# Audio tower, four blocks: the first layernorm and split of each turn's clips moved from VectorE to GpSimd, one turn ahead

### What is the reference?

```python
def cross_attn(xcat):
    mu = jnp.mean(xcat, axis=-1, keepdims=True)
    var = jnp.mean(jnp.square(xcat - mu), axis=-1, keepdims=True)
    xn = (xcat - mu) * jax.lax.rsqrt(var + LN_EPS) * ln_g + ln_b
    x1, x2 = jnp.split(xn, 2, axis=0)
    q = x1 @ Wq.T + bq
    k = x2 @ Wk.T + bk
    v = x2 @ Wv.T + bv
    ...                      # 8 heads of 8, softmax(q k^T * scale) v
    return out @ Wo.T + bo
x_origin, x_emap, x_lbp = jnp.split(x, 3, axis=1)
out_oe = cross_attn(jnp.concatenate((x_origin, x_emap), axis=0))
out_ol = cross_attn(jnp.concatenate((x_origin, x_lbp), axis=0))
return out_oe + out_ol
```

### What was edited?

GpSimd does the layernorm and the split of both clips of the next turn (`next_clip`): its sums over 64 columns are made as a tree of additions, and every instruction waits for the one before it. It starts for a lane once the load of the next clip has landed; SyncE issues that load when TensorE has turned the last third of the lane's present parts. The parts are in a buffer of their own (`ahead`, 2304 f32 a partition); the clip as loaded (`x`) and the squares lie in the same bytes, which the parts overwrite at the end. TensorE transposes straight from `ahead` at the start of a turn, without a wait for VectorE or ScalarE; VectorE waits for `ahead_ready` in the stage `sparse`, since the remainder of the split is kept in `prod`. The first two clips are loaded and prepared during the setup, and TensorE and SyncE wait for them before the first turn. The last turn loads and prepares the first clips once more, which nobody reads.

```diff
...
-                self.x = sb(f"x_{n}", [P, 12, 64])[:, :, :]
+                ahead = sb(f"ahead_{n}", [P, 2304])
+                self.ahead = ahead[:, :].bitcast(BF16).rearrange("p (s t c) -> p s t c", s=3, t=12)
+                self.ahead_sq = ahead[:, 0:768].rearrange("p (t d) -> p t d", t=12)
+                self.x = ahead[:, 768:1536].rearrange("p (t d) -> p t d", t=12)
+                self.ahead_stat = sb(f"ahead_stat_{n}", [P, 4, 12])
...
-                self.parts = part(0, 2304, BF16).rearrange("p (t a d) -> p t a d", t=12, a=6)
-                self.normed12 = part(3072, 768).rearrange("p (t d) -> p t d", t=12)
-                self.sq = part(4864, 768).rearrange("p (t d) -> p t d", t=12)
-                self.cent = part(4096, 768).rearrange("p (t d) -> p t d", t=12)
+                self.parts = part(0, 768, BF16).rearrange("p (t a d) -> p t a d", t=NT, a=6)
+                self.sq = part(4864, 256).rearrange("p (t d) -> p t d", t=NT)
+                self.cent = part(4096, 256).rearrange("p (t d) -> p t d", t=NT)
...
+        ahead_left = prod[:, 192:960].rearrange("p (t d) -> p t d", t=12)
...
+            for L in lanes:
+                pe.wait_ge(*first_ahead.at(L.n))
...
             def turn_features(st, L, src):
...
-                pe.wait_ge(*part1_copied.at(st, n))
-                pe.wait_ge(*parts_ready.at(st, n))
+                if st != "tok":
+                    pe.wait_ge(*part1_copied.at(st, n))
+                    pe.wait_ge(*parts_ready.at(st, n))
...
                 for s in range(3):
                     for t in range(NT):
-                        mm = pe.transpose(ps[:, s * 512 + t * P:s * 512 + (t + 1) * P],
-                                          L.parts[:, src * NT + t, 2 * s:2 * s + 2, :].rearrange("p a d -> p (a d)"),
-                                          identb[:, :])
+                        two = L.ahead[:, s, src * NT + t, :] if st == "tok" else \
+                            L.parts[:, t, 2 * s:2 * s + 2, :].rearrange("p a d -> p (a d)")
+                        mm = pe.transpose(ps[:, s * 512 + t * P:s * 512 + (t + 1) * P], two, identb[:, :])
...
             def features(st, L, srcs=1):
...
-                act.wait_ge(*part1_ready.at(st, L.n))
-                T = srcs * NT
-                act.activation(L.parts[:, 0:T, 1:5:3, :], L.parts[:, 0:T, 0:1, :].broadcast_to([P, T, 2, 64]), ACT.Copy)\
-                    .then_inc(*part1_copied.inc(st, L.n))
-                yield
+                if st != "tok":
+                    act.wait_ge(*part1_ready.at(st, L.n))
+                    act.activation(L.parts[:, :, 1:5:3, :], L.parts[:, :, 0:1, :].broadcast_to([P, NT, 2, 64]), ACT.Copy)\
+                        .then_inc(*part1_copied.inc(st, L.n))
+                    yield
...
         def _(pool):
-            def rstd(st, L, tag, T):
+            def rstd(st, L, tag):
...
-                pool.tensor_tensor(L.stat[:, 3, 0:T], L.stat[:, 2, 0:T], minus_half[:, 0:T], ALU.pow)\
+                pool.tensor_tensor(L.stat[:, 3, 0:NT], L.stat[:, 2, 0:NT], minus_half[:, 0:NT], ALU.pow)\
...
+            def next_clip(L, taken, last):
+                x, sq, stat = L.x, L.ahead_sq, L.ahead_stat
+                def step(i):
+                    finish(pool, i, taken)
+                def wide(k):
+                    return stat[:, k, :].unsqueeze(2).broadcast_to([P, 12, 64])
+                def row(name):
+                    return W(name).unsqueeze(1).broadcast_to([P, 12, 64])
+                def token_sums(src):
+                    step(pool.tensor_tensor(sq[:, :, 0:32], src[:, :, 0:32], src[:, :, 32:64], ALU.add))
+                    for m in (16, 8, 4, 2):
+                        step(pool.tensor_tensor(sq[:, :, 0:m], sq[:, :, 0:m], sq[:, :, m:2 * m], ALU.add))
+                    step(pool.tensor_tensor(stat[:, 0, :].unsqueeze(2), sq[:, :, 0:1], sq[:, :, 1:2], ALU.add))
+                token_sums(x)
+                step(pool.tensor_scalar(stat[:, 1, :], stat[:, 0, :], 1.0 / DIM, None, ALU.mult))
+                step(pool.tensor_tensor(x, x, wide(1), ALU.subtract))
+                step(pool.tensor_tensor(sq, x, x, ALU.mult))
+                token_sums(sq)
+                step(pool.tensor_scalar(stat[:, 2, :], stat[:, 0, :], 1.0 / DIM, EPS, ALU.mult, ALU.add))
+                step(pool.tensor_tensor(stat[:, 3, :], stat[:, 2, :], minus_half[:, :], ALU.pow))
+                step(pool.tensor_tensor(x, x, wide(3), ALU.mult))
+                step(pool.tensor_tensor(x, x, row("t_g"), ALU.mult))
+                step(pool.tensor_tensor(x, x, row("t_b"), ALU.add))
+                pairs = [L.ahead[:, s, :, :].rearrange("p t (a d) -> p t a d", a=2) for s in range(3)]
+                for a in range(2):
+                    step(pool.tensor_copy(pairs[0][:, :, a, :], x))
+                step(pool.tensor_copy(pairs[2][:, :, 0, :], x))
+                step(pool.tensor_tensor(ahead_left, x, pairs[0][:, :, 0, :], ALU.subtract))
+                for a in range(2):
+                    step(pool.tensor_copy(pairs[1][:, :, a, :], ahead_left))
+                finish(pool, pool.tensor_tensor(pairs[2][:, :, 1, :], ahead_left, pairs[1][:, :, 0, :], ALU.subtract), last, L.n)
+            pool.wait_ge(loaded, 160)
+            pool.wait_ge(*set_v.at("half"))
+            pool.wait_ge(first_loaded, 32)
+            for L in lanes:
+                next_clip(L, first_step, first_ahead)
             def stage(st, L):
...
+                if st == "tok":
+                    pool.wait_ge(clip_loaded[L.n], 16)
+                    next_clip(L, p_step, ahead_ready)
+                    return
                 for tag in {"sparse": ["ln", "norm"], "causal": ["ln", "rms"], "ffn2": ["rms"], "ffn1": ["ln", "ln2"],
...
-                    rstd(st, L, tag, 12 if st == "tok" else NT)
+                    rstd(st, L, tag)
...
         def _(sp):
+            clip_in = x.rearrange("b (t p) d -> b p t d", p=P)
...
+            for L in lanes:
+                sp.dma_start(L.x, clip_in[L.n]).then_inc(first_loaded, 16)
...
-            clip_in = x.rearrange("b (t p) d -> b p t d", p=P)
...
-            def load(turn):
+            def load_next(turn):
                 for L in lanes:
+                    sp.wait_ge(*pair.filled("tok", L.n, "turn", 2))
...
-                for s in turn_sems + [stored, turn_done]:
+                for s in turn_sems + clip_loaded + [stored, turn_done]:
...
                 for e in go.values():
...
-            load(0)
+            for L in lanes:
+                sp.wait_ge(*first_ahead.at(L.n))
             with sp.Fori(0, TURNS - 1) as turn:
-                for L in lanes:
-                    sp.wait_ge(*clip_read.at(L.n))
-                    sp.sem_clear(clip_loaded[L.n])
-                load(turn + 1)
+                load_next(turn + 1)
...
+            load_next(0)
...
-            start(dve.tensor_tensor(bias_p[:, 2, :], left, bias_p[:, 1, :], ALU.subtract))
...
-            start(dve.memset(minus_half[:, :], -0.5), "all")
+            start(dve.tensor_tensor(bias_p[:, 2, :], left, bias_p[:, 1, :], ALU.subtract), "all")
...
                 if beta is not None:
...
-            def split_tokens(st, L, T=NT):
-                x32 = L.normed12 if T == 12 else L.normed[:, :, :]
+            def split_tokens(st, L):
+                T, x32 = NT, L.normed[:, :, :]
...
             def tok(L):
...
-                dve.wait_ge(clip_loaded[n], 16)
-                yield from layernorm("tok", L, "ln", L.x, 12, L.normed12, W("t_g"), W("t_b"))
-                dve.nop().then_inc(*clip_read.inc(n))
-                split_tokens("tok", L, 12)
-                yield
...
+                for other in lanes:
+                    dve.wait_ge(*ahead_ready.at(other.n))
...
```

More of the change, by code:

```diff
@@ L393, in audio_tower @@
         skew_done = semaphore("skew_done")
+        first_loaded = semaphore("first_loaded")
+        first_ahead = start_signal("first_ahead")
         scan_loaded = semaphore("scan_loaded")
@@ L404, in next_turn @@
             eng.sem_clear(go[name])
-        clip_read = signal("clip_read")
         v_step = signal("v_step")
@@ L409, in audio_tower @@
         p_step = signal("p_step")
+        first_step = start_signal("first_step")
         var_ready = signal("var_ready")
@@ L414, in audio_tower @@
         parts_ready = signal("parts_ready")
+        ahead_ready = signal("ahead_ready")
         roped = signal("roped")
@@ L1351, in _ @@
             start(dve.memset(bias_t, 0.0), "cleared")
+            start(dve.memset(minus_half[:, :], -0.5), "half")
             dve.wait_ge(loaded, 160)
```

### Where does the old version spend its time?

The page is one execution under the profiler, slowest core; times in us unless marked ns, Lnnn a source line. Parts: engine busy times, 40 slices in busy tenths (PEclk is TensorE's granted clock), DMA queues, the critical chain, the costliest instruction groups (busy, mean ns, idle before and its releaser), DMA issues.

```text
span 6329.2 us, 69905 instructions
## 1 busy us (share of the span) xinstructions
PE 4557.5 (72%) x26128; PEld 2105.6 (33%) x26240; DVE 3706.8 (59%) x9277; ACT 2194.9 (35%) x3839; POOL 262.5 (4%) x228
## 2 busy tenths in 40 slices
PE   2776867768667677676776777767777677876777
PEld 1233332333323333233332333333333333323243
DVE  6655556655666556665566555756457564575655
ACT  1523234232343334332343323423234242342423
POOL 0000000000000000000000000000000000000000
PEclk9977878778887788876887868878788787887878
DMA  4000000000000000000000000000000000000000
GB/s 82 1 1 1 1 8 1 1 1 1 8 1 1 1 1 8 1 1 1 1 8 1 1 1 1 8 1 1 1 1 8 1 1 1 1 3 1 1 1 2
DMA packets 48215, 24.46 MB, mean 4 GB/s; under 512 B 42347, under 2 KB 46699, under 8 KB 47723
## 3 DMA queue, kind: packets, MB, share of 16 engines
q1 hardware_dynamic: 47851, 19.66, 1.6%
HBM read 15.24 MB, written 4.42 MB: 3 GB/s over the span
## 4 chain that ended last, share of the span: by engine, by line
PE 64%; DVE 25%; ACT 5%; issue 4%; DMA 1%; POOL 1%; SPq 0%; DVEq 0%
PE pair L619 8%; PE pair L591 7%; PE heads_bank L642 7%; PE pair L436 4%; PE pair L435 4%; PE pair L437 4%; DVE mc_t L1482 3%; PE pair L524 3%; PE heads_bank L841 2%; PE pair L879 2%; PE pair L720 2%; PE heads_bank L961 2%; PE pair L760 2%; PE turned_bank L619 2%; DVE arena L1425 2%
## 5 line engine op out<-in xcount | busy, mean ns | idle before, releaser
L1482 DVE TENSOR_REDUCE mc_t<-pair 128x1 f32<-128x512 f32 (+3 forms) x1552 | 954.4, 659 | 373.8 <-PE pair L591 251.5
L1027 ACT ACTIVATE prob_t<-pair 128x512 f32<-128x512 f32 (+3 forms) x1528 | 800.4, 574 | 726.0 <-PE pair L619 396.2
L591 PE MATMUL pair<-arena 32*128 32x512 f32 (+3 forms) x3104 | 1008.8, 667 | 15.5 <-DVE prod L1842 14.6
L524 PE MATMUL pair<-identb,arena 128*128 128x128 bf16 x2304 | 266.4, 306 | 1014.9 <-ACT arena L1008 647.4
L619 PE MATMUL pair<-q_t,arena 32*128 32x512 f32 (+3 forms) x3056 | 944.3, 619 | 0.0
L524 PEld LDWEIGHTS pair<-identb,arena 128*128 128x128 bf16 x2304 | 229.4, 141 | 1042.9 <-ACT arena L1008 690.6
L1237 POOL TENSOR_TENSOR stat<-stat,minus_half 128x4 f32<-128x4 f32 (+1 forms) x224 | 262.3, 1173 | 6059.2 <-DVE stat L1427 5958.0
L1008 ACT ACTIVATE arena<-arena 128x512 bf16<-128x512 bf16 (+1 forms) x160 | 114.5, 716 | 1074.4 <-DVE arena L1440 1074.4
L642 PE MATMUL heads_bank<-prob_t,arena 128*9 128x512 f32 (+4 forms) x3584 | 455.3, 580 | 22.3 <-ACT prob_t L1027 16.8
L1621 DVE TENSOR_TENSOR arena<-arena,pair 128x1024 f32<-128x1024 f32 (+1 forms) x304 | 348.1, 1188 | 196.7 <-PE pair L760 195.4
L436 PE MATMUL pair<-xt,w_ab 128*128 128x512 bf16 (+2 forms) x1040 | 433.0, 416 | 15.2 <-issue 14.9
(11 more groups left out here) (330 smaller groups left out, 7073.6 us busy)
## 6 DMA issues: line engine op xcount, KB each, us to landing
x<-in_x SPq DMA_DIRECT2D x16, 384.0 KB, 4.7
prob_t<-in_split SPq DMA_DIRECT2D x6, 512.0 KB, 3.5
skew<-prob_t SPq DMA_DIRECT2D x1, 2264.0 KB, 26.4
whole<-in_whole SPq DMA_DIRECT2D x1, 2099.0 KB, 7.5
out<-rows SPq DMA_DIRECT2D x16, 128.0 KB, 2.0
scan_t<-skew SPq DMA_DIRECT2D x1, 1224.0 KB, 6.6
rope<-in_whole SPq DMA_DIRECT2D x8, 64.0 KB, 7.0
prob_t<-in_split SPq DMA_DIRECT2D x16, 32.0 KB, 3.3
```

Of the source, the lines that this page charges most:

```text
L524: mm = pe.transpose(ps[:, s * 512 + t * P:s * 512 + (t + 1) * P], L.parts[:, src * NT + t, 2 * s:2 * s + 2, :].rearrange("p a d -> p (a d) ...
L591: mm = pe.matmul(ps[:, 0:cols], q[strip(h), it * P:(it + 1) * P], k[strip(h), 0:cols], start=True, stop=st != "causal")
L1027: act.activation(pb, ps, ACT.Exp, scale=0.25 if st == "causal" else 1.0).then_inc(*pair.free(st, i, "e", jt, h))
L1482: dve.tensor_reduce(neg, ps, AX.X, ALU.max, negate=True).then_inc(*pair.free(st, i, "m", it, h))
```

### How fast was the old version?

| | before |
|---|---|
| time, median of 3 | 6338.24 us (6337.75 to 6338.91) |
| profiled execution | 6331.5 us, span 6329.2 us |
| granted TensorE clock, mean | 0.805 |
| PE busy | 4557.5 us (72%) |
| DVE busy | 3706.8 us (59%) |
| ACT busy | 2194.9 us (35%) |
| POOL busy | 262.5 us (4%), 228 instructions |
| chain that ended last | PE 64%, DVE 25%, ACT 5%, issue 4%, DMA 1%, POOL 1% |

### Did it help?

New time over old: 0.977, so faster.

| | before | after |
|---|---|---|
| time, median of 4 | 6338.57 us (6337.75 to 6339.44) | 6192.8 us (6192.31 to 6194.48) |
| ratio | | 0.977 (95% interval 0.9754 to 0.9787) |
| profiled execution | 6331.5 us | 6193.28 us |
| span | 6329.2 us | 6191.2 us |

A forecast was written before the change was run, and what follows sets the result against it. The prediction took one serial chain at each turn's start, VectorE preparing two clips alone, as the bound. Gain 141, less 8 for disturbance and 20 for setup, made 113 us less: 6225 us, range 6190 to 6268.

The forecast's parts named there:

- the projection starts 17.6 us earlier: At each turn's start, VectorE's 22 us leave the chain: projection near 893.1 instead of 910.7, 141 us in eight turns.
- 1 us per turn for disturbed VectorE operations: In the attention stage, GpSimd's moved work disturbs VectorE operations: 1 us charged per turn, 8 us in all.
- at the start the two engines get in each other's way, 20 us: In the setup, GpSimd's first clips beside VectorE's weight conversions lengthen that phase by up to 44 us; half charged, 20 us.
- The sum.: Whole kernel: 141 us gained, less 8 for disturbance and 20 for the setup: 113 us less, 6225 us.
- The way to a slower kernel,: In the turns, GpSimd needs 217 us against 155, 62 late, less 17.6 saved, eight times: about 6690 us.
- the 155 us forecast: In the attention stage, GpSimd can begin near 898, its next operations come after 1050 us: 155 us of room.

### Why was the prediction right, and where its sum was off?

The forecast was 6225 us in a range of 6190 to 6268; the kernel took 6192.8 us, against 6338.57 before: inside the range, but only 3 us above its lower end, with a gain of 146 us for 113 forecast. The main cause is the one that was forecast: some 22 us of VectorE work, in which TensorE had nothing to do, left the chain that opens every turn. A turn went from 778.1 to 757.7 us on average, 20.4 us less in each of the seven turns behind the first, and the first lost 5.1 us through the setup ahead of it. Seven times 20.4 less 5.1 is 137.7, of 138.0 us between the two traces' spans.

**It is the lead that pays, not the relief of VectorE.** With the same GpSimd work placed at the start of its own turn the kernel took 6528.56 us, 194 more than before, since GpSimd needs 51.3 us for what took VectorE 22. With the work a turn ahead those 51.3 us are covered by an attention stage that leaves GpSimd another 94 us idle. Whether VectorE itself, with the same lead, would have found room for its 22 us in that stage was not tried.

**Step "the projection starts 17.6 us earlier": too small, 20.4 measured.** The terms were 25.9 us from VectorE's first reduction to the first projection, less 7.3 us of transposes and 1 us of copies. The 72 transposes took 6.4 us from start to the first projection with the copies hidden beside them, and the projection came 19.1 us sooner. Another 1.3 us came with TensorE's clock, which the sum did not have: a stretch of the attention behind the old chain was granted 0.90 of the full clock, 3.4 us of it about half, and the same stretch 1.00 after the change, where TensorE starts its transposes as soon as the turn is released. Just ahead of these 3.4 us TensorE did alike in both kernels (busy 1.87 of 3.00 us before, 1.95 of 3.00 after), so the difference must lie further back. With GpSimd's work put back at the start of its own turn, which makes the opening long again, the same stretch was granted 0.90 again. That points to the long opening as what costs the clock; no run changed the opening alone.

**Step "1 us per turn for disturbed VectorE operations": wrong, nothing measured.** With GpSimd's work and the clip loads removed from the turns, six turns took 757.74 us on average, against 757.77 with them, and VectorE's reductions from PSUM took 685 ns either way. The Trainium skill, "SBUF — State Buffer", section "Who interferes with whom", says which VectorE instructions meet GpSimd: those with two inputs in SBUF and the ones in a mode that uses both ports. The trace agrees: while GpSimd works in the attention stage, VectorE's inputs come from PSUM, at most one from SBUF (the sum of `pair`, which lies in PSUM, and `arena`, which lies in SBUF, took 684 ns, 685 before).

**Step "at the start the two engines get in each other's way, 20 us": right in kind, and nearly in size.** VectorE's conversions, casts and subtractions between SBUF tiles, took 68.5 us beside GpSimd and 45.7 us when GpSimd was made to wait for them, a difference of 22.8. The long transfer to `skew` started 26.4 us late, since SyncE issues it behind loads that wait for the seventh of the nine chunks to be converted; with GpSimd made to wait 23.3 us of that came back. The 3.1 us left are by how much the conversions started later than before, and that came from the two clip loads standing ahead of the constants: with these loads moved behind, the conversions started as early as before. The delay ate the first turn's whole gain. By the same section of the Trainium skill the shared pair is an exclusive lock; single casts of 0.70 us that took 1.9 us, about one GpSimd operation more, fit that. The runs show that overlap is the cause; which port is at work they can't show.

**The sum.** 141 - 8 - 20 = 113 us was forecast. By the traces it is 8 x 20.4 = 163 for the turns, nothing for the disturbance, and 25.5 for the setup (20.4 and the 5.1 by which the first turn came out behind): 138. So the error of 25 us is made of 22 us of turn starts that were underrated and 8 us of a fear that did not come true, less 5.5 us by which the setup was underrated. The medians give 146; the last 8 us, 0.1% of the time, no trace divides.

**The way to a slower kernel,** a GpSimd ten times slower than VectorE, was far off: in the turns its 128x768 operations took 1.47 to 1.81 us with two inputs, where VectorE's took 0.97 us, and 0.83 us for a cast, and the whole preparation took 2.3 times VectorE's time. The room was a little less than the 155 us forecast, 145 us from GpSimd's first operation to its next duty (898.54 to 1043.95), since that duty comes earlier too once the chain is gone. The Trainium skill, "GPSIMD Engine Reference", section 3.1, gives 1.96 times VectorE's time for a two-input addition of 2048 columns; 1.5 to 1.9 times were measured here at 768.

### What carries over to other kernels?

Where every turn opens with a serial chain on one engine, try moving that chain a turn ahead onto an idle engine, even a slower one; what it needs is buffers of its own and a stage long enough to cover it. As long as it is done in time, the gain is the chain (20.4 us a turn here) and not what the work costs the other engine (51.3 us). Before placing GpSimd work, look at what VectorE reads meanwhile: beside reductions from PSUM it was free, beside casts and two-input operations between SBUF tiles 51.3 us of it made VectorE 22.8 us slower. Work that is put into the setup should be checked for the same, since the longest transfer there may wait for the engine that it slows (here it started 26.4 us late).

### What did the runs show of the hardware that I had not expected?

- Half-height copies (64x1024 bf16 in SBUF) suffered most from GpSimd: 424 ns alone, 1025 and 1061 ns in two of the three groups beside it (729 in the third). Subtractions of 128x1024 rose from 1226 to 1484 ns, and those of 64x1024 from 1218 to 1673.
- Not every GpSimd operation slowed VectorE. Beside the narrow sums and the power of the second clip (55.6 to 63.2 us in the setup) VectorE's conversions kept their usual times within 0.1 us from 57.7 us on, and it was GpSimd that gave way: the four narrow additions took 4.13 us together, 1.72 alone.
- GpSimd pays in the collisions as well: its two clips took 65 us in the setup (15.32 to 80.26), 51.3 us beside the attention and 51.2 us alone in the setup, behind the conversions.
- In the kernel before, whose turns open with TensorE mostly idle for longer, a lower granted clock (0.90 on average, 3.4 us of it about half) shows 13 to 30 us behind the first projections, although these ran at 0.22 us for a 512-column matmul with 1.00 granted. In the changed kernel the same stretch is granted 1.00, and in the run whose turns open with GpSimd's 51.3 us it is 0.90 again.
- GpSimd's power is dear for its size: 2.3 us for 128x12 elements, where its 128x768 operations took at most 1.81 us in the turns.
